# Gates, first decay rows and the store of beta moved within the prologue of a decoder layer

### What is the reference?

```python
alpha = sigmoid(x @ Wa)          # decay of the state, one number per row and head
beta  = sigmoid(x @ Wb)
for t in range(64):
    state = state * alpha[t]
    err   = v[t] - state @ k[t]
    state = state + beta[t] * outer(k[t], err)
    o[t]  = state @ q[t]
# Wq, Wk, Wv, Wo: projections; q, k, v go through a 4-tap convolution and silu
# feed-forward: scale = max(mean(abs(w)), 1e-8); w = clip(round(w / scale), -1, 1)
```

### What was edited?

The four chunks of Wo are split in the order 9, 11, 8, 10, behind the gates' functions instead of in front of them: on ScalarE one chunk before each of the first four exponentials, on VectorE two between the first decay rows and one behind each of keys steps 0 and 1. The reciprocal and the transpose for beta go behind the fifth decay row, and the store of beta (BED) behind the stores of the first four units and the first two loads of decay factors; the load of beta waits for it. The sum of absolute values of w2 goes in front of the logarithm's result, that of w1 behind keys step 2; the two loads get semaphores of their own. The memsets of EN go behind step 3, the ternary scales from step 2 to 4, and the first ternary pieces from steps 3 and 5 to 5 and 7. TensorE waits for 8 split chunks instead of 12 before its first projection, and for all 12 before the full loop.

```diff
@@ -195,7 +195,7 @@
         TRH = TRB[1][:, :].bitcast(F16).rearrange("p (k t) -> p k t", k=4)
 
 
-        names = "ld_const ld_w0 ld_w1 ld_w2 ld_w3 ld_tern ld_tern2 w_split w_hi tern_sum tern_all tern_done zeroed conv_scaled idle_zero".split()
+        names = "ld_const ld_w0 ld_w1 ld_w2 ld_w3 ld_tern ld_tern1 ld_tern2 w_split w_hi tern_sum tern_all tern_done zeroed conv_scaled idle_zero".split()
 
         owned = {
             "sync": """ld_x0 ld_x1 st_xh0 st_xh1 st_eq0 st_eq1 st_be ld_xt0 ld_xt1 ld_xt2 ld_eq0 ld_eq1 ld_pv0 ld_pv1 ld_en0 ld_en1 ld_t0 ld_t1
@@ -259,6 +259,7 @@
         DECB = [BANK[0:2], BANK[5:7]]
         UNITS = G * NP
         FIRST = NP
+        LATER = (9, 11, 8, 10)
         AT_STEP = [1] * 6 + [2] * 11 + [0]
 
         def units_of(v, k):
@@ -321,9 +322,7 @@
                 if g == 4:
                     sp.dma_start(WRAW[0], w2).then_inc(S["ld_tern"], 16)
             sp.wait_ge(S["ln_step"], at(13 * G))
-            sp.dma_start(WRAW[1], w1).then_inc(S["ld_tern"], 16)
-            sp.wait_ge(S["gate_v"], at(6))
-            sp.dma_start(BED, BET).then_inc(S["st_be"], 16)
+            sp.dma_start(WRAW[1], w1).then_inc(S["ld_tern1"], 16)
             def store_eq(n):
                 g, p, s = n // NP, n % NP, n % 2
                 sp.wait_ge(S["dec_exp"], at(n + 1))
@@ -333,7 +332,6 @@
                 store_eq(n)
             for s in range(2):
                 sp.wait_ge(S[f"st_xh{s}"], at(64))
-            sp.wait_ge(S["st_be"], at(16))
 
 
             def load_eq(k):
@@ -426,6 +424,8 @@
                 if after(k, 8):
                     sp.wait_ge(S["lane"], batches(back(k, 8), LANE_OPS, 7))
                     sp.nop(nofuse=True)
+                else:
+                    sp.wait_ge(S["st_be"], at(16))
                 src = BED.rearrange("p (b i) -> b p i", i=BL)[ds(g * 2 + off // 8, 1)]
                 sp.dma_start(BLN[:, :], src.rearrange("o p i -> (o p) i")).then_inc(S["ld_bl"], 16)
 
@@ -511,10 +511,11 @@
                     sp.wait_ge(S["vw_mm"], at(2 * ((G - 1) * NH + 8)))
                     rows(1)
 
-            sp.wait_ge(S["zero_e"], at(2))
             stored_eq(NP)
             load_eq((0, 0))
             load_eq((0, 1))
+            sp.wait_ge(S["gate_v"], at(6))
+            sp.dma_start(BED, BET).then_inc(S["st_be"], 16)
 
             def step(v, k):
 
@@ -534,6 +535,7 @@
                 if v is None and k[1] == NH + AHEAD - 1:
                     load_gram((0, 0))
                     store_inverses((0, 0))
+                    sp.wait_ge(S["zero_e"], at(2))
                     sp.wait_ge(S["st_le"], at(16))
                     load_inverses((0, 0))
                     store_norms((0, 0))
@@ -769,8 +771,6 @@
                     act.wait_ge(S["tr_done"], at(2 * g + c + 1))
                     A_.activation(XB[:, s, c, :], PJ[2 * s + c][:, :], ACT.Copy).then_inc(S["xh_done"], 1)
                 split(g)
-            for n in range(8, 12):
-                split(n)
 
             act.wait_ge(S["z_done"], at(G))
             act.wait_ge(S["gate_v"], at(2))
@@ -788,7 +788,8 @@
                     ins = A_.activation(EQB[s][:, 8 * i:8 * i + 8, :], DECB[s][i][:, :].rearrange("p (h t) -> p h t", h=8), ACT.Exp)
                 ins.then_inc(S["dec_exp"], 1)
 
-            for n in range(FIRST):
+            for n, c in enumerate(LATER):
+                split(c)
                 exponents(n)
 
             def tap(h, b):
@@ -990,7 +991,7 @@
                 V_.tensor_copy(ZG[:, NP * g:NP * g + NP, :], BANK[4 + g % 2][:, 0:128].rearrange("p (a n) -> p a n", a=NP)).then_inc(S["z_done"], 1)
 
             def split(n):
-                dve.wait_ge(S["w_hi"], n + 1)
+                dve.wait_ge(S["w_hi"], (n if n < 8 else 8 + LATER.index(n)) + 1)
                 sl = slice((n % 4) * 2048, (n % 4 + 1) * 2048)
                 hi, lo = (WH[:, n // 4, sl], WL[:, n // 4, sl]) if n < 8 else [WOS[:, k].rearrange("p n e -> p (n e)")[:, sl] for k in range(2)]
                 V_.scalar_tensor_tensor(lo, SCR[:, sl], WS, hi, ALU.mult, ALU.subtract).then_inc(S["w_split"], 1)
@@ -1018,19 +1019,18 @@
             za = ZG[:, :, 0:16]
             V_.scalar_tensor_tensor(LTA, za, -1.0, za, ALU.mult, ALU.max).then_inc(S["gate_v"], 1)
             V_.tensor_scalar(LTM, za, 0.0, None, ALU.min).then_inc(S["gate_v"], 1)
-            for n in range(7, 12):
-                split(n)
+            split(7)
             dve.wait_ge(S["gate_s"], at(2))
             V_.tensor_scalar(GEX, GEX, 1.0, None, ALU.add).then_inc(S["gate_v"], 1)
-            dve.wait_ge(S["gate_v"], at(3))
-            V_.reciprocal(BEA.rearrange("p g h a -> p g a h"),
-                          GEX[:, 1].rearrange("p (g a) h -> p g a h", a=NP)).then_inc(S["gate_v"], 1)
+
+            def abs_sum(n):
+                dve.wait_ge(S[("ld_tern1", "ld_tern")[n]], 16)
+                V_.tensor_reduce(SMALL[:, n:n + 1], WRAW[1 - n], AX_X, ALU.add, apply_absolute_value=True).then_inc(S["tern_sum"], 1)
+
+            abs_sum(1)
             dve.wait_ge(S["gate_s"], at(3))
             V_.tensor_tensor(LA, LTM, LTA, ALU.subtract).then_inc(S["gate_v"], 1)
             dve.wait_ge(S["gate_v"], at(4))
-            V_.transpose(BET, BEA.rearrange("p g h a -> p (g h a)")).then_inc(S["gate_v"], 1)
-            dve.wait_ge(S["gate_v"], at(5))
-
             for s in range(2):
                 dve.wait_ge(S[f"st_xh{s}"], at(64))
 
@@ -1040,13 +1040,17 @@
                 V_.tensor_tensor(RHQ[n % 2], CST[:, C_MQ:C_MQ + 64][:, None, :].broadcast_to([P, NH, T]),
                                  LA[:, n, :][:, :, None].broadcast_to([P, NH, T]), ALU.mult).then_inc(S["rhq_done"], 1)
 
-            for n in range(FIRST + AT_STEP[0]):
+            decay_rows(0)
+            decay_rows(1)
+            split(LATER[0])
+            decay_rows(2)
+            split(LATER[1])
+            for n in range(3, FIRST + AT_STEP[0]):
                 decay_rows(n)
-            for u in range(2):
-                V_.memset(EN[u], 0.0).then_inc(S["zero_e"], 1)
-            dve.wait_ge(S["ld_tern"], 32)
-            for n in range(2):
-                V_.tensor_reduce(SMALL[:, n:n + 1], WRAW[1 - n], AX_X, ALU.add, apply_absolute_value=True).then_inc(S["tern_sum"], 1)
+            V_.reciprocal(BEA.rearrange("p g h a -> p g a h"),
+                          GEX[:, 1].rearrange("p (g a) h -> p g a h", a=NP)).then_inc(S["gate_v"], 1)
+            dve.wait_ge(S["gate_v"], at(5))
+            V_.transpose(BET, BEA.rearrange("p g h a -> p (g h a)")).then_inc(S["gate_v"], 1)
 
             def ternary_scales():
                 dve.wait_ge(S["tern_all"], 1)
@@ -1131,10 +1135,17 @@
                     decay_rows(n)
                 if k[1] == 14:
                     lane_scales((0, 0))
+                if k[1] in (0, 1):
+                    split(LATER[2 + k[1]])
                 if k[1] == 2:
+                    abs_sum(0)
+                if k[1] == 3:
+                    for u in range(2):
+                        V_.memset(EN[u], 0.0).then_inc(S["zero_e"], 1)
+                if k[1] == 4:
                     ternary_scales()
-                if k[1] in (3, 5):
-                    ternary(0, k[1] // 4)
+                if k[1] in (5, 7):
+                    ternary(0, k[1] // 6)
                 if k[1] in (15, 17):
                     ternary(1, k[1] // 16)
 
@@ -1333,7 +1344,7 @@
 
             for n in range(FIRST):
                 decays(n)
-            pe.wait_ge(S["w_split"], 12)
+            pe.wait_ge(S["w_split"], 8)
             pe.wait_ge(S["zeroed"], 2)
 
             def project(h, b):
@@ -1467,6 +1478,7 @@
                     keys_step(k)
                     return
                 if begins(v):
+                    pe.wait_ge(S["w_split"], 12)
                     pe.wait_ge(S["dec_exp"], at(UNITS))
                 w = back(v)
                 alone = not exists(k)
```

### What does the profiler show before the change?

One profiled execution on the slowest core, in us unless ns is written; L12 is line 12 of the kernel. 1 busy time (PEld: TensorE's weight loads), 2 busy tenths in 40 slices (PEclk: granted clock), 3 DMA queues, 4 the chain that ended last, 5 costly groups with the idle time before them and its releaser, 6 DMA issues.

```text
span 2185.4 us, 59916 instructions
## 1 busy us (share of the span) xinstructions
PE 2015.9 (92%) x22768; PEld 1277.9 (58%) x22768; DVE 1832.2 (84%) x2894; ACT 1537.3 (70%) x2881; POOL 1020.9 (47%) x1376
## 2 busy tenths in 40 slices
PE   2389899999999999999999999999998889999997
PEld 2234465665666565666566565666565557777776
DVE  7788888999889899888988898888876678787773
ACT  3488777777777777777777777777766656766674
POOL 1005774462728264463828264562829012443444
PEclk9999999999999999999999999999999999999999
DMA  8536533243333323332333333233332311111100
GB/s 283 205 118 206 158 86 94 81 105 86 86 90 90 102 77 94 91 96 82 98 98 77 87 96 94 82 101 86 79 97 79 77 32 45 40 39 38 50 12 21
DMA packets 360811, 199.87 MB, mean 91 GB/s; under 512 B 304336, under 2 KB 313296, under 8 KB 358608
## 3 DMA queue, kind: packets, MB, share of 16 engines
q1 hardware_dynamic: 360528, 196.04, 31.7%
HBM read 123.87 MB, written 72.09 MB: 90 GB/s over the span
## 4 chain that ended last, share of the span: by engine, by line
PE 70%; ACT 13%; DVE 7%; issue 6%; DMA 2%; POOL 1%; SPq 1%; ACTq 0%; POOLq 0%; DVEq 0%
PE PS L1348 22%; PE PS L1362 14%; PE PS L1426 5%; PE PS L1441 5%; ACT XN L831 4%; PE PS L1399 4%; ACT Y L808 3%; DVE Y L1079 3%; PE PS L1564 3%; PE PS L1531 3%; PE PS L1592 3%; PE PS L1550 2%; PE PS L1383 2%; PE PS L1390 2%; DMA XP<-in_x 1%
## 5 line engine op out<-in xcount | busy, mean ns | idle before, releaser
L1079 DVE SCALAR_TENSOR_TENSOR Y<-PS,CW,Y 128x504 f32<-128x504 f32 (+2 forms) x1536 | 1114.0, 732 | 207.9 <-ACT Y L801 173.8
L1348 PE MATMUL PS<-XT,WH 128*128 128x512 f16 x2048 | 615.5, 382 | 5.9 <-DVE Y L1079 5.9
L801 ACT ACTIVATE Y<-PS,CW 128x512 f32<-128x512 f32 x512 | 394.0, 773 | 308.1 <-PE PS L1348 290.4
L1362 PE MATMUL PS<-WOS,XN 128*128 128x256 f16 x3072 | 377.5, 273 | 15.5 <-DVE XN L1094 14.4
L1348 PE MATMUL PS<-XT,WL 128*128 128x512 f16 x1024 | 389.7, 381 | 0.0
L1362 PEld LDWEIGHTS PS<-WOS,XN 128*128 128x128 f16 x3072 | 298.5, 98 | 109.9 <-DVE XN L1094 24.1
L622 POOL TENSOR_SCALAR KD<-SCR 128x32 f32<-128x32 f32 x16 | 6.1, 383 | 656.8 <-DMA SCR<-PGD 656.8
L647 POOL TENSOR_TENSOR SCR<-SCR 128x31 f32<-128x31 f32 (+15 forms) x496 | 286.2, 577 | 38.9
L644 POOL TENSOR_TENSOR SCR<-SCR 128x31 f32<-128x31 f32 (+15 forms) x496 | 269.4, 543 | 38.9
L1348 PEld LDWEIGHTS PS<-XT,WH 128*128 128x128 f16 x2048 | 168.7, 98 | 203.3 <-issue 34.5
L831 ACT ACTIVATE XN<-PS,KN 128x256 f32<-128x256 f32 x512 | 212.2, 465 | 17.3 <-PE PS L1362 17.3
(11 more groups left out here) (143 smaller groups left out, 2786.5 us busy)
## 6 DMA issues: line engine op xcount, KB each, us to landing
PGD<-SCR SPq DMA_DIRECT2D x128, 256.0 KB, 2.1
SCR<-PGD SPq DMA_DIRECT2D x128, 256.0 KB, 3.2
EQD<-XN SPq DMA_DIRECT2D x32, 512.0 KB, 2.6
SCR<-EQD SPq DMA_DIRECT2D x128, 128.0 KB, 2.6
SCR<-QND SPq DMA_DIRECT2D x128, 128.0 KB, 3.1
SCR<-in_wall SPq DMA_DIRECT2D x8, 1024.0 KB, 6.9
SCR<-PGD SPq DMA_DIRECT2D x64, 128.0 KB, 3.0
ED<-SCR SPq DMA_DIRECT2D x16, 512.0 KB, 2.9
```

Of the source, the lines that this page charges most:

```text
L801: A_.activation(Y[:, b, :], PJ[b][:, :], ACT.Identity, scale=CW[:, h[1] % NH, cw0 + 3:cw0 + 4], bias=CW[:, h[1] % NH, cw0 + 4:cw0 + 5]).th ...
L1079: V_.scalar_tensor_tensor(yv[:, :, m:T], pv[:, :, 0:T - m], CW[:, h[1] % NH, cw0 + 3 - m:cw0 + 4 - m], yv[:, :, m:T], ALU.mult, ALU.add).t ...
L1348: ins = mm(PJ[b][:, :], wt[:, c, w0:w0 + P], XT[:, g % 3, xi, :], start=(n == 0), stop=(n == 5))
L1362: ins = mm(VWB[:, E * i:E * i + E], VHL[:, vk, n, P * a:P * a + P], WOS[:, wk, 2 * (w[1] % NH) + n, :], start=(t == 0), stop=(t == 5))
```

### How long did it take before?

| what | value |
|---|---|
| time, median of 3 (lowest to highest) | 2178.52 us (2175.92 to 2178.89) |
| profiled execution: its own time, its span | 2187.18 us, 2185.4 us |
| TensorE, VectorE, ScalarE, GpSimd busy | 92%, 84%, 70%, 47% of the span |
| chain of waits, by engine | PE 70%, ACT 13%, DVE 7%, issue 6%, DMA 2% |
| granted TensorE clock over the span | 0.99 |

### Faster or slower?

The edit hardly moved the run time (-0.33%).

| what | before | after |
|---|---|---|
| time, median of 20 runs each, alternated (lowest to highest) | 2181.28 us (2175.68 to 2189.69) | 2174.43 us (2168.07 to 2184.85) |
| ratio after / before, 95% interval | | 0.9967 (0.9955 to 0.998) |
| profiled execution: its own time, its span | 2187.18 us, 2185.4 us | 2168.97 us, 2167.2 us |
| start of the first decay row | 92.92 us | 81.81 us |
| start of the first convolution (step 0) | 109.93 us | 100.28 us |

The change makes the kernel faster by 0.33% (0.2 to 0.45%), or 7.2 us (4.4 to 9.8 us) of 2181 us; the two medians differ by 6.85 us.

The account below looks back on a forecast made before the run. Between about 76 and 110 us a dependent chain, no full engine, was the bound. The first convolution's 10.4 us lead, less 1.5 us in early steps, left about 9 us; less 0.5 us, 8.5 us: 2170.0 us, range 2166.0 to 2174.2 us.

Parts of the forecast that it names:

- The lead at the first decay row: Prologue: Wo's last chunk, its split and the reciprocal leave its way; start at about 81.8 us, 11 us earlier.
- The lead at the first convolution: Step 0 at 99.5 us against 109.93 us, 10.4 us earlier, with about 8.6 us of splits and beta in front.
- slow matmuls behind gaps between the decay units: Decay units on TensorE: new gaps could keep matmuls slow for a unit or two; 0.5 us taken off.
- What the added VectorE work gives back in the early steps: Steps 0 to 3: two splits, one sum and memsets add about 7.8 us of VectorE; 1.5 us lost.
- this wait as room for the added work: Before step 2: the wait of 3.94 us takes half of the about 7.8 us added to VectorE.
- only shift: Later steps, bound by ScalarE's exponentials and table loads, and the full loop start earlier but are otherwise unchanged.
- The forecast sum of 8.5 us: Whole kernel: about 9 us left after the early steps, less 0.5 us for slow decay matmuls.

Follow-up runs that it names:

- both edits together: Changed kernel with GpSimd making the low parts of chunks 8 and 10 and the memsets, and chunk 11's split behind the fourth decay row: ratio 0.9956 to kernel before.

### Why was the prediction right?

A "step" is one of the 18 passes that project, convolve and multiply keys and queries in front of the full loop over heads, counted from 0. A "split" makes the low float16 part of a chunk of weights on VectorE, behind the high part on ScalarE; chunks 8 to 11 are Wo. A "decay row" is VectorE's input for one unit of decay factors. Differences between traces are taken from the start of VectorE's last common operation, the split of chunk 7.

The main cause of the measured 0.33% (ratio 0.9967, 0.9955 to 0.998) is that the first decay row no longer stands behind the last chunk of Wo, its split and beta. It starts at 81.81 us instead of 92.92 us, and 8.7 us of these 11.1 us arrive where the full loop begins (252.0 instead of 260.6 us, with starts of 76.09 and 75.99 us for the common operation). With the splits of Wo alone put back in front of the first decay row it starts 9.5 us later, and 5.6 us of that are lost where the full loop begins, the largest of the parts.

- The lead at the first decay row was forecast as 11 us and measured as 11.1 us.
- The lead at the first convolution was forecast as 10.4 us. It was 9.8 us in one profile of the changed kernel and 10.9 us in another; the 1.1 us between them are slow matmuls in the fourth decay unit (1.97 us instead of 1.12 us for two). The prediction had taken off 0.5 us for such slow matmuls behind gaps between the decay units; they came in one of the two executions, and had no effect at the end: both profiles have the full loop begin at the same distance, 175.9 and 176.0 us.
- What the added VectorE work gives back in the early steps was forecast as 1.5 us. The lead at step 5 was 8.4 us in one profile and 9.6 us in the other, so 1.3 us were given back. VectorE does set the pace there: one more reduction of 2.2 us in step 1 delayed step 5 by 2.2 us and the full loop by 2.3 us. The 4.6 us of splits, 2.2 us of sum and 1.0 us of memsets cost so little because VectorE had waited there before. From step 0 to step 2 the kernel before took 15.9 us, with 3.94 us of waiting for ScalarE, and the changed kernel took 16.0 us with 4.6 us more work. The prediction counted this wait as room for the added work, which was right in kind. That it was as long as that was in part luck of the one profile of the kernel before: TensorE stood idle for 2.12 us, then ran at the clock's lower level (1.06 us for a pair that takes 0.59 us), which made about 0.8 us of the 3.94 us. With all these matmuls fast and the splits out of the way, the two steps took 15.1 us. How often the kernel before runs slow there, no run shows.
- The later steps "only shift", as forecast, and in part they do more: they swallow differences. The same reduction in step 9 delayed the full loop by nothing, since before step 11 VectorE waits 4.0 to 5.1 us for ScalarE, which waits for a store of decay factors. Of the 1.2 us between the two profiles of the changed kernel at step 10, 0.1 us is left at step 11; but of the 6.6 us lost with the splits back in front, 6.1 us are left.
- The forecast sum of 8.5 us stands beside 8.7 us at the start of the full loop and 7.2 us (4.4 to 9.8 us) in the time. The predicted 2170.0 us was reckoned from a median of three runs, 2178.52 us; the median of 20 runs was 2181.28 us. That explains 2.8 of the 4.4 us by which 2174.43 us stands above the forecast; the time came out just above the range's upper end of 2174.2 us, while the forecast ratio, 2170.0 / 2178.52 = 0.9961, lies within the measured interval.

The parts, each undone alone and read at the start of the full loop: with the splits of Wo put back in front of the gates' functions 5.6 us were lost, with beta and its store put back 3.1 us, with the sums put back in front of the first convolution 0.8 us. They add up to 9.5 us beside the whole lead of 8.7 us. At the last weight load of the same kind, some 1500 us later, they are 6.5, 2.1 and 1.1 us beside a lead of 8.9 us over the second profile of the changed kernel, so they last, to about 1 us. These are readings of one trace each; in time only the whole change was resolved. With the sums, memsets and ternary work alone moved in the kernel before, 1.7 us were gained, so the rival that the gain was the work leaving VectorE's queue in front of the first convolution is out as the main cause. With beta late and only its store put back in front, 6.2 us were lost: the third exponential waited 8.98 us for a store of decay factors behind it in the DMA queue's program.

Open: why the same matmuls behind a wait of the same length are slow in one execution and fast in another, and whether any of the follow-up edits, 0.9 to 1.8 us earlier at the full loop, is faster in time; their intervals (about 0.2% to either side, or 4 us) are wider than that. Of the 0.9 us gained with the fourth decay row in front of chunk 11, 0.1 us is left at the end of the full loop.

### What carries over to other kernels?

In a prologue with several engines, find the operation that starts the long dependent chain (here the first decay row, with TensorE, ScalarE, VectorE and a store behind it) and put everything that it doesn't need behind it, but check each later place: the same 2.2 us of work cost 2.2 us in a step that its engine paced, and nothing at the full loop in a step in front of a longer wait. When a producer is moved back, move its DMA store back as well, since a queue's program stops at a store whose data are late. And when the effect is smaller than the scatter of the time, read it as distances between named operations in the traces, from a common start, and take a second profile of both kernels before trusting a microsecond.

### What did the runs show of the hardware?

**The scatter of the time goes with the clock.** Over the 20 runs of the changed kernel the time falls from 2184.28 and 2184.85 us at a mean granted clock of 0.986 to 2168.07 us at 0.995: a straight line through them has 18.6 us per 0.01, with a correlation of -0.96. For 29 runs of the kernel before in a later comparison it is 19.2 us per 0.01. The two profiled executions differ in this as well. Windows of the kernel before and then of the changed one (length, then busy us and instructions of TensorE's matmuls, its weight loads, VectorE, ScalarE and GpSimd, then the granted clock, DMA share and GB/s):

```profile
1750.00:2000.00 250.00, 224.12 (x3121) 172.20 (x3120) 198.52 (x401) 158.99 (x286) 82.07 (x90) 0.97 0.14 40
2000.00:2200.00 200.00, 162.54 (x2148) 127.39 (x2146) 120.59 (x241) 116.50 (x205) 84.73 (x95) 0.94 0.08 25
```

```profile
1750.00:2000.00 250.00, 224.00 (x3200) 173.54 (x3194) 201.68 (x409) 164.16 (x294) 91.40 (x101) 0.99 0.15 40
2000.00:2200.00 200.00, 145.26 (x1985) 114.54 (x1984) 111.22 (x221) 105.74 (x187) 75.58 (x85) 0.97 0.07 24
```

By the first and the last weight load of the off-diagonal products, before and after, the lead is 8.6 us at the start of the full loop and 8.3 us near its end:

```profile
L1383 PEld LDWEIGHTS PS<-SCR x2048: 100/108/155, 260.6 to 1772.9; 32*32 32x32 f32 x187
```

```profile
L1394 PEld LDWEIGHTS PS<-SCR x2048: 101/108/153, 252.0 to 1764.6; 32*32 32x32 f32 x187
```

So 9.9 of the 18.2 us between the spans arise behind 1773 us, in code that the change does not touch, where the granted clock was 0.97 and 0.94 in one execution and 0.99 and 0.97 in the other. The second profile of the changed kernel settles that it is not the change: its stretch behind the last such weight load (1765.8 us) took 412.5 us, as long as in the kernel before, with 0.95 and 0.96, against 402.6 us in the first profile. Over all fourteen profiles this stretch took 402.6 to 419.6 us, the longest at a mean clock of 0.986 and the shortest at 0.994, while from 250 to 1750 us the granted clock was 1.00 in the three profiles of the two kernels. So most of the scatter arises behind this point (9.9 of the 11.1 us between the two spans of the changed kernel). Why the clock falls there more in one execution than in another is open.

**A wait of the same length may or may not bring the slow clock.** Behind an idle time of 2.14 us the fourth decay unit's pair of matmuls took 1.97 us in the changed kernel's first profile; with the sums in front of step 0, behind an idle time of 2.14 us too, it took 1.12 us:

```profile
93.35 1.12 PE L1339 MATMUL PS<-XB,CST 128*128 128x512 f32 x2 [2.14 <-DVE XB L1039]
```

In nine traces waits of 1.29 to 1.88 us brought no slow matmuls. Behind 2.12 us, in the kernel before, the first pair was fast and the next ones slow. The granted clock doesn't show every slow matmul either: the first decay unit's, behind 8.30 us of idle time in the changed kernel, took 2.07 us for a pair that takes 1.02 us, while it read 1.00 (83 to 87 us).

**GpSimd can hold up VectorE.** A decay row on VectorE, with two inputs in SBUF, took 4.67 us instead of 1.22 us while GpSimd multiplied 2048 columns in place (5.66 us). The page "SBUF — State Buffer" of the Trainium skill (section "SBUF: two separate sides") says that GpSimd and a VectorE operation with two SBUF inputs share a pair of ports that one of them locks for its whole instruction. The blocked row fits that, though it ended at 99.52 us, 0.65 us before GpSimd's operation is shown to end. A later row of the same form does not fit: it took 1.22 us from 107.78 us while GpSimd's second such operation was shown from 104.29 to 109.65 us. With both edits together the row at 109.36 us took 1.22 us as well, under an operation shown from 103.97 to 110.31 us. So the lock is seen in one case here and not in two others; the spans on GpSimd are rough, and no run shows what makes the difference.
